# A ViT tower's second attention begins with 13 images, and the other images' rows and keys are made inside its loop

### What does this kernel compute?

```python
def _L0_ffn_ref(x, gate_w, w1, b1, w2, b2):            # 8 experts, D_FF = 1024, top-1
    expert_idx = jnp.argmax(router_probs, axis=-1)
    for e in range(NUM_EXPERTS):
        h = jax.nn.gelu(x_flat @ w1[e] + b1[e], approximate=False)
        y = h @ w2[e] + b2[e]
        out = out + jnp.where(expert_idx == e, expert_w, 0.0)[:, None] * y
def _L1_attn_ref(h_t, W_DQ, ...):                      # 8 heads, latents of 32
    c_q  = h_t @ W_DQ + b_DQ;  c_kv = h_t @ W_DKV + b_DKV
    q, k = heads of (c_q @ W_UQ, c_q @ W_QR), (c_kv @ W_UK, h_t @ W_KR)
    attn = softmax(q k^T * scale);  o = attn @ (c_kv @ W_UV)
    return o @ W_O + b_O
def _L1_ffn_ref(hidden, ...):                          # 16 experts, top-1, and a shared one
    shared = silu(hidden @ shared_gate_w.T) * (hidden @ shared_up_w.T) @ shared_down_w.T
    return shared + expert_sum
h = h + _L0_ffn_ref(_layernorm(h), ...)
h = h + _L1_attn_ref(_layernorm(h), ...)
h = h + _L1_ffn_ref(_layernorm(h), ...)
```

### What does the change do?

The shared gate and up weights are loaded as soon as the last expert tile's hidden product is done, ahead of the gathers, and TensorE turns these eight blocks before the gathered rows arrive; the down weights are loaded behind the gathers and turned inside the shared expert's stage (after its parts 5 and 6). Rows are layernormed in parts of two tiles. Only tiles 0 to 3, the latents and the keys of the first 13 images come ahead of the loop over pairs; the rest is the list FILL, one entry in each of the loop's first ten steps, behind that step's scores. The attention's output bias is added by GpSimd inside the loop and no longer by VectorE ahead of it. In the first expert layer the last tile's hidden rows are turned ahead of the output product of the tile before it, and its second-layer weights are copied to a buffer of their own. Six of the late expert weights are split: four go when eight shared blocks are turned, two when all twelve are; the down weights of the second expert layer are queued behind these.

```diff
...
         chunks = [sT.rearrange("p f n -> p (f n)")[:, 1024 * n:1024 * n + 1024] for n in range(4)]
         spare_hidden = [[[xT.rearrange("p k n -> p (k n)")[:, 0:KC * FF0]]],
                         [[sg.rearrange("p s n -> p (s n)"), columns[:, 0:1024], columns[:, 1024:2048]], chunks[0:3]]]
-        spare_out = [[[columns[:, 0:FF0 // P * ED]]],
+        spare_out = [[[columns[:, 0:FF0 // P * ED]], spare_hidden[0][0]],
                      [[columns[:, 2048:2560], spare_down[:, 0, :], spare_down[:, 1, :]],
                       [chunks[3][:, 0:512], chunks[3][:, 512:1024], xT[:, 0, 0:512]]]]
         counts_over, tile_cmp = [], []
...
         LAST_PAIR = [min(B - 1, (P * t + P - 1) // S) // 2 for t in range(NT)]
         DRAIN = 4
         HEADS1 = 4
-        GATE_UP_LATE = E1 - 6
+        GATE_UP_LATE = [E1 - 6, E1 - 2]
         IMAGE_BLOCKS = [(0, 13 * S), (13 * S, 13 * S), (26 * S, 6 * S)]
 
 
             return (6 if v < SF // P else 2) + v % 2
 
         LATENT_TILES = [(0, 4), (4, 8), (8, NT)]
+        LATENT_BANK = [4, 5, 5, 2, 2, 3]
+        KEY_BANK = [6, 7, 6, 7, 3, 5, 2, 3, 2, 3, 2, 3]
+        FILL = [("tile", 4), ("tile", 6), ("latent", 2), ("latent", 3), ("keys", 4), ("keys", 6),
+                ("tile", 8), ("latents", 4), ("keys", 8), ("keys", 10)]
+
+        def keys_before(pair):
+
+            return 4 if 2 * pair + 1 < 13 else 8 if 2 * pair + 1 < 26 else 12
+
+        def turned_at(t1):
+
+            return max(LAST_PAIR[t1 - 1] + HEADS1 + 2, len(FILL))
         LATENTS = [(which, bl) for bl in range(len(BLOCKS)) for which in range(2)]
         e_of = [E0, E1]
         nt_of = [NT0, NT1]
             sp.wait_ge(slots_ready, 1)
             sp.wait_ge(scattered, 16 * NT)
             unrolled(NT0, (rows0, 0), (b2_rows, 1))
+            sp.wait_ge(hid_mm[0], 2 * NT0)
+            load(sp, "shared_g")
+            load(sp, "shared_up")
             for t in range(NT):
                 sp.wait_ge(gathered[t], 16)
-                if t < 6:
-                    load(sp, ("shared_g", "shared_up", "shared_d")[t // 2], slice(t % 2, t % 2 + 1))
-            load(sp, "gate_up", slice(0, GATE_UP_LATE))
+            load(sp, "shared_d")
+            load(sp, "gate_up", slice(0, GATE_UP_LATE[0]))
+            sp.wait_ge(w_mm, 8)
+            load(sp, "gate_up", slice(*GATE_UP_LATE))
             sp.wait_ge(w_mm, 12)
-            load(sp, "gate_up", slice(GATE_UP_LATE, E1))
+            load(sp, "gate_up", slice(GATE_UP_LATE[1], E1))
             sp.wait_ge(o1_mm, NT)
             load(sp, "down")
             experts(1)
                 pool.tensor_tensor(out=pv, in0=pv, in1=sm1[:, i % 3, :].rearrange("p (g o) -> p g o", o=1)
                                    .broadcast_to((P, 8, S)), op=ALU.mult).then_inc(p1_norm, 1)
 
+            def add_bias(t):
+                pool.tensor_tensor(out=h[:, t, :], in0=h[:, t, :], in1=bias_o[:], op=ALU.add).then_inc(bias_added, 1)
+
+            pool.wait_ge(prep_out, prep_done(len(PREP) - 1))
+            pool.wait_ge(xn_ready, 3 * NT)
+            for t in range(2):
+                add_bias(t)
             for i in range(PAIRS):
                 normalise1(i)
+                if 2 + i < NT:
+                    add_bias(2 + i)
             scatter(1)
             store_rows(1)
...
+            def filled(at):
+                if at >= len(FILL):
+                    return
+                what, v = FILL[at]
+                if what == "tile":
+                    xT_out(2, v)
+                    xT_out(2, v + 1)
+                elif what == "keys":
+                    keys_out(v)
+                    keys_out(v + 1)
+                else:
+                    latent(v)
+                    if what == "latents":
+                        latent(v + 1)
+
+            act.preload_act_table_set("natural_log_exp_and_others")
+            act.wait_ge(y_mm[0], NT0 + 1)
+            for v in range(8):
+                weights_out(v)
+            act.wait_ge(at1_zeroed, 1)
             deviation(2, 0)
             deviation(2, 1)
-            for bl, (t0, t1) in enumerate(LATENT_TILES):
-                for t in range(t0, t1):
-                    xT_out(2, t)
-                    for part in (2, 3):
-                        if t == parts_of(2)[part - 2][1] - 1:
-                            deviation(2, part)
-                latents(bl)
-                keys_out(bl)
+            xT_out(2, 0)
+            xT_out(2, 1)
+            deviation(2, 2)
+            xT_out(2, 2)
+            xT_out(2, 3)
+            deviation(2, 3)
+            deviation(2, 4)
+            latent(0)
+            latent(1)
+            for v in range(4):
+                keys_out(v)
...
                 act.activation(pv, pv, ACT.Exp, scale=SCALE1).then_inc(p1_exp, 1)
 
             for at in range(PAIRS + HEADS1 + 1):
+                filled(at)
                 if 3 <= at < PAIRS + 3:
                     contexts1(at - 3)
                 if 2 <= at < PAIRS + 2:
...
+                if v in (5, 6):
+                    weights_out(2 * v - 2)
+                    weights_out(2 * v - 1)
...
-            def spare_w2(i, s, k):
+            def spare_w2(i):
                 if i == 0:
                     arrived(dve, "w2")
-                else:
+                if i == NT0 - 1:
+                    dve.wait_ge(hid_mm[0], 2 * NT0)
+                elif i:
                     dve.wait_ge(y_mm[0], i + 1)
                 n = FF0 // P * ED
-                dve.tensor_copy(spare_out[0][0][0], w2[:, bass.ds(expert[i] * n, n)]).then_inc(spare_out_ready[0], 1)
+                dve.tensor_copy(spare_out[0][i == NT0 - 1][0], w2[:, bass.ds(expert[i] * n, n)])\
+                   .then_inc(spare_out_ready[0], 1)
...
+            spares0 = spare_of(0)
+            for at in range(NT0 + 2):
+                if 2 <= at <= NT0:
+                    spare_w2(at - 2)
+                if 1 <= at <= NT0:
+                    take_hid0(at - 1, (at - 1) % 2, (at - 1) // 2)
+                if at < NT0:
+                    spares0(at, at % 2, at // 2)
+                if at == NT0:
+                    spare_w2(NT0 - 1)
+                if at >= 2:
+                    take_y0(at - 2, at % 2, (at - 2) // 2)
...
-            dve.wait_ge(xn_ready, 3 * NT)
-            dve.wait_ge(prep_out, prep_done(len(PREP) - 1))
-            ch.did(dve.tensor_tensor(out=h[:], in0=h[:], in1=over(bias_o[:], NT), op=ALU.add))
-            ch.wait()
...
+                dve.wait_ge(bias_added, t + 1)
...
-            def turn_shared_weights():
-                for v in range(12):
...
+            expert_for0, turn_rows0 = expert_of(0), turn_rows(0)
+            for at in range(NT0 + 2):
+                if 1 <= at <= NT0:
+                    expert_for0(at - 1, (at - 1) % 2, (at - 1) // 2)
+                if at < NT0:
+                    turn_rows0(at, at % 2, at // 2)
+                if 2 <= at <= NT0:
+                    turn_hidden0(at - 2, at % 2, (at - 2) // 2)
+                if 1 <= at <= NT0:
+                    hidden0(at - 1, (at - 1) % 2, (at - 1) // 2)
+                if at == NT0:
+                    turn_hidden0(NT0 - 1, (NT0 - 1) % 2, (NT0 - 1) // 2)
+                if at >= 2:
+                    out0(at - 2, at % 2, (at - 2) // 2)
...
+            def fill(at):
+                if at >= len(FILL):
+                    return
+                what, v = FILL[at]
...
+                    if v == 8:
+                        pe.wait_ge(keys_ready, 8)
+                    turn_normed(2, v)
+                    turn_normed(2, v + 1)
+                elif what == "keys":
+                    keys1(v)
+                    keys1(v + 1)
+                else:
+                    latent(v)
+                    if what == "latents":
+                        latent(v + 1)
+
+            turn_shared_weights(0, 8)
+            for t in range(4):
+                turn_normed(2, t)
+            latent(0)
+            latent(1)
             pe.wait_ge(y_ready[0], NT0)
-            for bl, (t0, t1) in enumerate(LATENT_TILES):
-                for t in range(t0, t1):
-                    turn_normed(2, t)
-                latents(bl)
-                keys1(bl)
-            pe.wait_ge(keys_ready, 12)
+            for v in range(4):
+                keys1(v)
+            pe.wait_ge(w_ready, 8)
 
             def scores1(i):
+                pe.wait_ge(keys_ready, keys_before(i))
                 if i >= 2:
                     pe.wait_ge(s1_taken, i - 1)
...
                     scores1(at)
+                fill(at)
...
                 for t0, t1 in parts_of(3)[0:4]:
-                    if LAST_PAIR[t1 - 1] + HEADS1 + 2 == at:
+                    if turned_at(t1) == at:
+                        if t0 == 0:
+                            pe.wait_ge(keys_ready, 12)
                         for t in range(t0, t1):
                             turn_normed(3, t)
...
                 if v == 4:
```

(94 more changed lines are left out.)

### Where does the old version spend its time?

One profiled execution on the slowest core, in us unless ns is written; L12 is line 12 of the kernel. 1 busy time (PEld: TensorE's weight loads), 2 busy tenths in 40 slices (PEclk: granted clock), 3 DMA queues, 4 the chain that ended last, 5 costly groups with the idle time before them and its releaser, 6 DMA issues.

```text
span 619.1 us, 11564 instructions
## 1 busy us (share of the span) xinstructions
PE 533.7 (86%) x3980; PEld 336.5 (54%) x3980; DVE 281.3 (45%) x639; ACT 250.9 (41%) x685; POOL 104.9 (17%) x168
## 2 busy tenths in 40 slices
PE   3698896999986869999997168799989879989998
PEld 2587454888864625554554143467745553334496
DVE  4648444556633135454451433157633538852321
ACT  0374585544541123444434054446632107761100
POOL 2100203443100601000000510022200331116000
PEclk9799796999995679999998678959998999999999
DMA  9959574432259210111110489000071021212020
GB/s 189 216 149 330 140 302 180 131 54 44 53 139 325 85 53 27 52 45 46 50 36 26 143 314 375 2 1 2 1 223 50 35 78 55 85 44 78 11 69 11
DMA packets 65785, 65.75 MB, mean 106 GB/s; under 512 B 25753, under 2 KB 56063, under 8 KB 65698
## 3 DMA queue, kind: packets, MB, share of 16 engines
q1 hardware_dynamic: 61784, 55.06, 29.8%
q0 software_dynamic: 3104, 8.26, 3.9%
q10 hardware_dynamic: 842, 1.71, 1.4%
HBM read 51.21 MB, written 13.80 MB: 105 GB/s over the span
## 4 chain that ended last, share of the span: by engine, by line
PE 70%; DVE 7%; DMA 6%; ACT 6%; issue 6%; POOL 3%; SPq 1%; ACTq 0%; DVEq 0%; POOLq 0%
PE psum L1687 24%; PE psum L2047 19%; PE psum L1698 12%; POOL sorted_x L707 3%; PE psum L1901 3%; DMA arena<-in_x 2%; PE psum L1939 2%; PE psum L1916 2%; PE psum L2118 2%; PE psum L2099 1%; PE psum L2148 1%; PE psum L1793 1%; DMA arena<-in_L_ffn_shared_up_w 1%; PE psum L2128 1%; ACT xT L845 1%
## 5 line engine op out<-in xcount | busy, mean ns | idle before, releaser
L2047 PE MATMUL psum<-arena 128*64 (+3 forms) x620 | 138.3, 481 | 6.5 <-ACT arena L1000 3.7
L1698 PE MATMUL psum<-ident,arena 128*128 128x128 f32 (+2 forms) x543 | 87.7, 301 | 38.7 <-DMA arena<-in_L_ffn_shared_gate_w 12.7
L1698 PEld LDWEIGHTS psum<-ident,arena 128*128 128x128 f32 (+2 forms) x543 | 64.0, 155 | 71.8 <-issue 27.8
L2047 PEld LDWEIGHTS psum<-arena 128*64 128x64 f32 (+1 forms) x620 | 53.0, 126 | 71.9 <-issue 58.2
L1687 PE MATMUL psum<-xT,arena 128*128 128x512 f32 (+1 forms) x240 | 85.7, 513 | 0.5 <-DVE arena L1557 0.5
L2047 PE MATMUL psum<-xn,arena 128*64 128x256 f32 (+2 forms) x292 | 71.2, 436 | 0.0
L1687 PE MATMUL psum<-arena 128*128 128x256 f32 (+1 forms) x240 | 60.9, 409 | 10.1 <-DMA arena<-in_L_tok_b_proj 5.5
L1687 PEld LDWEIGHTS psum<-xT,arena 128*128 128x128 f32 x240 | 42.5, 196 | 39.9 <-issue 38.4
L1687 PEld LDWEIGHTS psum<-arena 128*128 128x128 f32 (+1 forms) x240 | 45.7, 197 | 22.5 <-issue 11.1
L2047 PE MATMUL psum<-xT,arena 128*64 128x512 f32 (+1 forms) x128 | 55.7, 576 | 0.0
L1000 ACT ACTIVATE arena<-psum,b1T 128x64 f32<-128x64 f32 x208 | 43.9, 362 | 17.1 <-PE psum L1698 17.1
(11 more groups left out here) (201 smaller groups left out, 789.4 us busy)
## 6 DMA issues: line engine op xcount, KB each, us to landing
arena<-in_L_ffn_w SPq DMA_DIRECT2D x16, 1024.0 KB, 10.1
arena<-in_L_ffn_gate_up_proj SPq DMA_DIRECT2D x16, 512.0 KB, 10.1
arena<-in_L_ffn_down_proj SPq DMA_DIRECT2D x8, 512.0 KB, 7.7
arena<-sorted_x SPq DMA_DIRECT2D x26, 128.0 KB, 2.4
sorted_y<-arena POOLq DMA_DIRECT2D x26, 128.0 KB, 2.1
arena<-in_x SPq DMA_DIRECT2D x12, 192.0 KB, 14.4
sorted_x<-arena SPq DMA_DIRECT2D x2, 1024.0 KB, 6.7
contexts<-arena SPq DMA_DIRECT2D x16, 128.0 KB, 1.7
```

The source lines that it names most:

```text
L1698: return pe.transpose(dst, src, ident[0:ident_n, 0:ident_n])
L2047: last = pe.matmul(dst[r], left[:, r], right, start=c == 0, stop=c == len(lefts) - 1)
```

### How fast was the old version?

| what | value |
|---|---|
| measured time, median of 3 | 623.37 us (622.96 to 629.44) |
| the profiled execution | 620.98 us, its span 619.1 us |
| granted TensorE clock, mean | 0.912 |
| busy: TensorE / VectorE / ScalarE / GpSimd | 533.7 / 281.3 / 250.9 / 104.9 us |
| one GELU activation (L1000), 128 by 64, x208 | 362 ns mean |
| DMA mean | 106 GB/s |

### Faster or slower?

The edit saved 4.0% of the run time.

The changed kernel takes 595.7 us, median of 4 (593.29 to 600.76), against 623.16 us before, median of 4 (617.29 to 629.44): a ratio of 0.960, interval 0.950 to 0.970. The ratio leaves out the slowest of the four executions before (629.44 us), which ran in a slower state, and so compares means of 596.4 and 621.2 us. The profiled execution has a span of 593.3 us (619.1 before) and a mean granted clock of 0.937 (0.912).

A forecast was written before the change was run, and what follows sets the result against it. TensorE was taken to set the end, mostly waiting between the first expert layer and the attention loop. Gain 33 us, less 12 in the loop, 2.5 for down turns and 2 for late loads: 16 us less, 607 us, range 599 to 615.

The forecast's parts named there:

- First scores sooner: Between first expert layer and attention loop: first scores come at about 365 us, 33 us sooner.
- Work moved into the loop: Attention loop: second block, part of a third and six tiles' turns, all TensorE work, add 12 us.
- the clock of the loop's start I leave as it was: Start of the attention loop: granted clock, 0.64 before, assumed unchanged by the change.
- The last tile's turn: End of first expert layer: last tile's GELU hides behind an output product, gathers estimated 3 us sooner.
- What was given back behind the loop: Behind the attention loop: down weights' turns add 2.5 us, late loads may cost 2 us.
- The down blocks' turns: Shared expert's stage: turning the down weights there adds 2.5 us.
- The late loads: Second expert layer: loads queued behind the weight turns may cost 2 us.
- The rival named in the prediction: Whole attention loop: low TensorE clock, broken up by ScalarE's copies, about 630 us; chance of slower 0.03.

### Why was the prediction wrong?

The prediction was 607 us, 599 to 615, by a sum of 16 us less; the time is 595.7 us. The direction and the largest term were right. The step that failed is the clock of the attention loop, left as it was; the smaller terms were mis-sized both ways and nearly cancel.

- **First scores sooner: right.** Predicted 33 us sooner, measured 35.3 us, counted from the start of the last expert tile's hidden product (74.2 us before, 39.0 after), or 32.5 us against a second profile of the kernel before. This is the main cause of the gain: TensorE turns eight blocks of shared weights while the last expert rows are stored and the gathers begin, and makes one block of images ahead of the loop and not three. Put back one by one, loading the weights behind the gathers costs 10.5 us at the first scores and making all blocks ahead of the loop 16.6 us; with both put back the kernel took 618.7 us, which can't be told from the 621.1 us of the kernel before timed beside it (ratio 0.990 to 1.001).
- **Work moved into the loop: right in TensorE time, wrong in what it costs.** The prediction put 12 us into the loop. The loop has 57.09 us of TensorE work with the fill and 44.81 without it, both at 1.00, so the fill is 12.3 us. But the loop grew by 4.6 us only, from 54.9 to 59.5.
- **The step that failed: "the clock of the loop's start I leave as it was".** Before, TensorE was granted 0.55, nearly all of it the low level, over 15.0 us behind the first pairs, and 0.53 over 14.4 us in a second profiled execution. A loop with the same work at 1.00 took 49.05 us (measured with the fill computed ahead of it), so the low clock cost 54.9 - 49.05 = 5.9 us, and in the profiled execution after the change, with 1.00 over the whole loop, they are back. The fill then costs 10.5 us of time, as 1.8 us of it go into gaps: -5.9 + 10.5 = +4.6. It isn't the fill alone: with the fill ahead of the loop and the loads early the clock stayed at 1.00, with the loads late and the fill in the loop too, and only with both put back was the low stretch there again (0.56 over 15.7 us, loop 54.82 us). With one profile each, chance is not excluded, and why either would suffice stays open. The two kernels with the fill ahead of the loop do nearly the same in the 27 us before it (22.85 us busy of 27.88 at 0.90, 22.22 of 27.25 at 0.92) and in the first pairs (1.88 us of 3.71 in both), and only one of them is granted the low clock behind.
- **The last tile's turn: a term that was too small.** Hiding the GELU was put at 3 us, and the last expert rows landed 5.2 us sooner, or 3.6 against the second profile of the kernel before; with only the turn put back the stretch was 21.1 us (16.2 with it, 21.3 and 19.8 before). The sum had no term for the product behind the wait, which ran at the low clock for all or part of its time: 6.6 us, and 5.0 in the second profile, for what takes 3.7 once TensorE doesn't wait.
- **What was given back behind the loop: too small.** 4.5 us were predicted, 7.5 measured (0.86 + 2.78 + 3.88). The down blocks' turns, put at 2.5 us, cost 0.9: the shared stage has 1.6 us more TensorE work (36.47 us for 34.83), and the rest went into gaps. The late loads, put at 2 us, cost 2.7 to 2.8: the 4 MB of down weights run into the scatter, whose last part lands in 4.87 us, and in 2.10 once they are sent first. The 3.9 us from the second expert layer's first rows to the end had no term, and the rows show them mostly as clock: about 2.0 lie in that expert layer, whose first product took 3.55 us for 1.90 (0.51 granted from 475.6 to 482.6 us, 1.00 before), and 1.8 behind it, where the first 64 products took 29.45 us for 27.75 (0.66 from 529.6 to 534.6 us, 1.00 before). Part of this comes without the change: in the second profile of the kernel before the first product took 2.98 us and the stretch 113.3, for 112.2 in the first. Sending the down weights first left 115.5 us of 116.1. Why the clock fell at these two places is not shown.

The errors sum to it: -5.9 of clock and -1.5 of gaps and rounding in the loop (4.6 for 12), -2.2 at the last tile, -0.1 on the way to the first scores, +3.0 behind the loop, so 6.7 us more gain than the predicted 16.5, which makes 23.2. From the 623.4 us on record, 23.2 us less would be 600.2 us, just inside the stated range. The other 4.3 us, up to the medians' 27.5 (or 1.6, up to the 24.8 us between the means behind the ratio), are not the change's as far as the traces show: 2.6 of them lie ahead of it in the profiled executions. So that the time fell below 599 us is in part chance, while the 5.9 us of clock stand in the rows.

The rival named in the prediction, a low clock over the whole loop and about 630 us, didn't come: none of the four profiled executions with the fill in the loop has less than 0.98 over its loop.

### What carries over to other kernels?

Moving work out of the fill and drain of a pipeline is worth the engine's idle time there and, where TensorE's rows show a low granted clock behind such a hole, that stretch too: price both, and say what a full clock would make of the rows. Time stages from an event ahead of the change, since here the same work ahead of it wandered by 7 us between executions, more than a third of the forecast. A load that loses its early place in a queue is paid where it lands: look what runs there.

### What did the runs show of the hardware?

The granted clock was not told by the work just ahead of it. Two kernels with the same first pairs (1.88 us busy of 3.71) and nearly the same 27 us before them had 1.00 and 0.56 behind. The low stretch lasted about 15 us in which TensorE was busy all the time (15.66 us of 15.66), on small products and turns. Behind the first pairs it came in both profiled executions of the kernel before and in the one with both parts put back, and in none of the five that had at least one of the two parts; each of those kernels was profiled once, so how often it comes in each is not known. The executions without a profile leave this open: 15 us at 0.55 make about 0.011 of the mean clock of a 620 us span (an estimate from these rows), and the four executions with only the fill put ahead of the loop had means of 0.938, 0.938, 0.918 and 0.916, the profiled one being the first.

The clock also fell where TensorE had not been idle at all. In the changed kernel it was busy for 14.56 of the 14.56 us from 420.04 us on, from 430.62 us with 40 small router products among its work, and was granted 0.57, mostly the low level, from 434.60 to 438.60 us, still busy all the time. A stretch of 4 to 8 us like it stands in the shared expert's stage of all eight profiles.
